# A four-stage image kernel pipelined over pairs: L3's first products moved among the last agg parts, its norms into the attention, offset convolutions split, Gram products one round later

### What is the reference?

```python
x = x + L0(gn(x))   # conv 1x3, depthwise 5x5 dilated, depthwise 1x5, and a Gram-matrix term (t3 = shifted x . x)
x = x + L1(gn(x))   # 1x1 qkv; agg = 1x1(depthwise 5x5(qkv)); linear attention on both; projection; batch norm
x = x + L2(gn(x))   # offsets = conv3x3(x); bilinear warp of x by the offsets
x = x + L3(gn(x))   # below
# L1, for the heads of qkv and of agg:
vk = einsum("bhdn,bhen->bhde", v1, relu(k)); out = einsum("bhde,bhen->bhdn", vk, relu(q))
out = out[:, :, :-1] / (out[:, :, -1:] + ATT_EPS)
# L3, per image, head and quarter fold:
centers = adpool(q)                                   # 2 x 2 pooled centres
cn = centers / clip(norm(centers), eps); xn = q / clip(norm(q), eps)
sim = sigmoid(beta + alpha * einsum("bmc,bnc->bmn", cn, xn))
sim = sim * (argmax over m)
cluster = (einsum("bmn,bnc->bmc", sim, v) + value_centers) / (sim.sum(-1) + 1)
patches = einsum("bmn,bmc->bnc", sim, cluster)        # then a 1x1 conv
```

### What was edited?

No operation is added or taken out; the order of calls changes on TensorE, ScalarE and VectorE. Normalisation 3, the means, centres, projections and dots of L3 and its norm rounds 0 and 1 move from the next step's head to the end of the body; norm rounds 2 to 4 stand ahead of `l1_att`. The centres' norms become a function of their own on TensorE. The second half of an offset convolution (`l2_off`) is called apart from the first. The Gram products (`dot`) run three rounds behind the transposes. On VectorE `l0_add` of block 0 stands ahead of the first warp step, and the taps (`l0_t8`) are dealt out anew.

```diff
--- before.py
+++ after.py
@@ -558,8 +558,10 @@
                 def rounds(n0, n1):
                     for n in range(n0, n1):
                         turn(n)
-                        if n >= 2:
-                            dot(n - 2)
+                        if n >= 3:
+                            dot(n - 3)
+                    if n1 == NG:
+                        dot(NG - 3)
 
                 return rounds
 
@@ -766,6 +768,8 @@
                 for im in range(2):
                     last = mm(b[0:HC, im * 16:(im + 1) * 16], wt["wc_im"][:, im, :], hbar_q, start=True, stop=True)
                 last.then_inc(vd.full.sem, 1)
+
+            def l3_centre_norms(v):
                 pe.wait_ge(ctr_sq.sem, ctr_sq.at(v))
                 pe.wait_ge(vd.free.sem, vd.free.at(v, VD.freed()))
                 b = VD.bank()
@@ -914,22 +918,19 @@
                     for c in range(4):
                         att_base(v, c)
                 if u is not None:
-                    l3_centres(u)
+                    for g in range(2, 5):
+                        l3_norm(u, g)
                 if v is not None:
                     for c in range(4, NCH):
                         att_base(v, c)
-                if u is not None:
-                    l3_through(u)
-                if v is not None:
                     l1_att(v)
                 if u is not None:
-                    l3_dots(u)
-                    for g in range(4):
+                    for g in range(5, 9):
                         l3_norm(u, g)
                 if p is not None:
                     gn0(p)
                 if u is not None:
-                    for g in range(4, 2 * NJ + 1):
+                    for g in range(9, 2 * NJ + 1):
                         l3_norm(u, g)
                 rounds = l0_convs(p) if p is not None else None
                 if p is not None:
@@ -958,18 +959,19 @@
                     l2_off(v, 0, 0)
                 if p is not None:
                     l0_turn_gram(p)
+                    l0_out(p, 0)
                 if v is not None:
                     l2_off(v, 0, 1)
                 if p is not None:
-                    l0_out(p, 0)
                     l0_out(p, 1)
                 if v is not None:
                     l2_off(v, 1, 0)
-                    l2_off(v, 1, 1)
                 if p is not None:
                     l0_out(p, 2)
                     l0_out(p, 3)
                     gn1(p)
+                if v is not None:
+                    l2_off(v, 1, 1)
 
             def body(p, v):
 
@@ -982,7 +984,8 @@
                         agg_qk(p, c)
                     if v is not None and c in OFF_AT:
                         l2_off(v, OFF_AT[c], 0)
-                        l2_off(v, OFF_AT[c], 1)
+                    if v is not None and c == NCH - 1:
+                        gn3(v)
                     if p is not None:
                         agg_v(p, c)
                         ends.append(A.n)
@@ -990,13 +993,24 @@
                             agg_vk(p, c - 2)
                         if c >= 1:
                             agg_turn(p, c - 1, ends[c - 1])
-                if v is not None:
-                    gn3(v)
+                    if v is not None and c in OFF_AT:
+                        l2_off(v, OFF_AT[c], 1)
                 if p is not None:
                     heads(p, 0)
                     agg_vk(p, NCH - 2)
+                if v is not None:
+                    l3_centres(v)
+                if p is not None:
                     agg_turn(p, NCH - 1, ends[NCH - 1])
+                if v is not None:
+                    l3_centre_norms(v)
+                if p is not None:
                     agg_vk(p, NCH - 1)
+                if v is not None:
+                    l3_through(v)
+                    l3_dots(v)
+                    l3_norm(v, 0)
+                    l3_norm(v, 1)
 
             def step(p, v, u):
                 head(p, v, u)
@@ -1203,12 +1217,11 @@
                 if v is not None:
                     heads(v, 1)
                 if u is not None:
-                    l3_centres(u)
-                    l3_norms(u, 0, 4)
+                    l3_norms(u, 2, 9)
                 if p is not None:
                     gn0(p)
                 if u is not None:
-                    l3_norms(u, 4, 2 * NJ)
+                    l3_norms(u, 9, 2 * NJ)
                     l3_roots(u)
                 if p is not None:
                     l0_convs(p)
@@ -1229,10 +1242,11 @@
                     l2_off(v, 0, 1)
                     l2_hats(v, 0)
                     l2_off(v, 1, 0)
+                    l2_hats(v, 1)
+                if p is not None:
+                    gn1(p)
+                if v is not None:
                     l2_off(v, 1, 1)
-                    l2_hats(v, 1)
-                if p is not None:
-                    gn1(p)
 
             def body(p, v):
 
@@ -1246,18 +1260,22 @@
                         agg_qk(p, c)
                     if v is not None and c in OFF_AT:
                         l2_off(v, OFF_AT[c], 0)
-                        l2_off(v, OFF_AT[c], 1)
+                    if v is not None and c == NCH - 1:
+                        gn3(v)
                     if p is not None:
                         agg_v(p, c)
                         if c >= 1:
                             agg_turn(p, c - 1)
+                    if v is not None and c in OFF_AT:
+                        l2_off(v, OFF_AT[c], 1)
                     if v is not None and c + 3 < NSUB:
                         l2_hats(v, c + 3)
-                if v is not None:
-                    gn3(v)
                 if p is not None:
                     heads(p, 0)
                     agg_turn(p, NCH - 1)
+                if v is not None:
+                    l3_centres(v)
+                    l3_norms(v, 0, 2)
 
             def step(p, v, u):
                 head(p, v, u)
@@ -1818,47 +1836,24 @@
 
             def head(p, v, u):
 
-                if u is not None:
-                    gn3(u)
-                if v is not None:
-                    heads(v, 0)
-                if u is not None:
-                    l3_means(u)
-                if v is not None:
-                    l1_kv(v, 1)
+                if v is not None:
                     heads(v, 1)
-                    att_base(v, 0)
-                    att_base(v, 1)
-                if u is not None:
-                    l3_centres(u)
-                if v is not None:
-                    att_base(v, 2)
-                    att_base(v, 3)
-                if u is not None:
-                    l3_centre_norms(u)
-                if v is not None:
-                    for c in range(4, NCH):
+                    for c in range(NCH):
                         att_base(v, c)
-                if u is not None:
-                    l3_centres_scaled(u)
-                    l3_through(u)
-                if v is not None:
                     l1_att(v)
-                if u is not None:
-                    l3_dots(u)
                 if p is not None:
                     gn0_stats(p)
                     gn0(p)
                     dve.wait_ge(h_ready[0].sem, h_ready[0].at(p))
-                    l0_t8(p, 0, 5)
+                    l0_t8(p, 0, 3)
                 if u is not None:
                     l3_norms(u)
                 if p is not None:
-                    l0_t8(p, 5, 7)
+                    l0_t8(p, 3, 5)
                 if u is not None:
                     l3_cosines(u)
                 if p is not None:
-                    l0_t8(p, 7, 9)
+                    l0_t8(p, 5, 9)
                 if u is not None:
                     l3_select(u)
                 if p is not None:
@@ -1881,23 +1876,25 @@
                     gn2(v)
                 if u is not None:
                     l3_out(u, 0, NCH)
-                if p is not None:
-                    l0_t8(p, 16, 17)
+                if v is not None:
+                    l2_low(v, 0)
+                if p is not None:
                     l0_gram(p)
                 if v is not None:
-                    l2_low(v, 0)
+                    l2_low(v, 1)
                 if p is not None:
                     l0_weights(p)
-                if v is not None:
-                    l2_low(v, 1)
-                if p is not None:
-                    l0_t8(p, 17, T8_DVE)
+                    l0_t8(p, 16, T8_DVE)
                     dve.sem_inc(t8_done.sem, 1)
                 if v is not None:
                     peak(v, 0)
+                if p is not None:
+                    l0_add(p, 0)
+                    l0_stats(p, 0, 2)
+                if v is not None:
                     l2_step(v, 0)
                 if p is not None:
-                    for r in range(len(BLOCKS)):
+                    for r in range(1, len(BLOCKS)):
                         l0_add(p, r)
                         l0_stats(p, 2 * r, min(2 * r + 2, NCH))
```

(21 more changed lines are left out.)

### What does the profiler show before the change?

How to read it: one execution, slowest core, us unless ns; L and a number is a source line. 1 busy time by engine, 2 the same in 40 slices (tenths; PEclk the granted TensorE clock), 3 DMA queues, 4 the chain that set the end, 5 groups by cost and what they waited for, 6 DMA issues and landing times.

```text
span 4295.7 us, 97303 instructions
## 1 busy us (share of the span) xinstructions
PE 3400.6 (79%) x40872; PEld 2160.1 (50%) x40872; DVE 3052.2 (71%) x5170; ACT 1537.9 (36%) x2289; POOL 108.2 (3%) x285
## 2 busy tenths in 40 slices
PE   3699479978898879978898988988899878987105
PEld 1266236654465646654455645655456545655004
DVE  6600769858796769957797678957797587952993
ACT  1121135413542235413452235513553235513321
POOL 0000000000000000000000000000000000000000
PEclk9899789978998699978999689977899698986656
DMA  1000000010001000020001000020001000010000
GB/s 41 1 2 22 29 1 2 17 49 16 2 3 51 16 16 2 4 64 16 2 2 51 16 16 2 3 65 16 1 3 35 33 16 2 3 50 16 0 1 30
DMA packets 27077, 76.94 MB, mean 18 GB/s; under 512 B 5600, under 2 KB 23392, under 8 KB 23392
## 3 DMA queue, kind: packets, MB, share of 16 engines
q1 hardware_dynamic: 26592, 70.26, 5.1%
HBM read 41.34 MB, written 16.06 MB: 13 GB/s over the span
## 4 chain that ended last, share of the span: by engine, by line
PE 64%; DVE 22%; issue 6%; ACT 4%; DMA 2%; SPq 1%; DVEq 0%; POOL 0%; ACTq 0%; POOLq 0%
PE bank L643 19%; PE bank L660 10%; DVE xP L1409 8%; PE bank L753 5%; PE bank L524 5%; PE bank L796 4%; DVE arena_v L1580 3%; PE bank L806 3%; DVE arena_v L1572 3%; PE bank L702 2%; PE bank L553 2%; PE bank L893 2%; PE bank L721 1%; PE bank L613 1%; PE bank L822 1%
## 5 line engine op out<-in xcount | busy, mean ns | idle before, releaser
L1572 DVE TENSOR_TENSOR arena_v<-arena_v,hr_f 128x392 f32<-128x392 f32 x1600 | 866.1, 561 | 71.2 <-ACT arena_v L1156 48.2
L643 PE MATMUL bank<-S,w_qk 64*128 64x448 f16 x8400 | 816.2, 351 | 3.5 <-ACT qa L1106 3.5
L1580 DVE TENSOR_TENSOR arena_v<-arena_v 128x392 f32<-128x392 f32 x1280 | 717.7, 561 | 3.3
L643 PEld LDWEIGHTS bank<-S,w_qk 64*128 64x128 f16 x8400 | 401.3, 93 | 403.7 <-issue 7.0
L1409 DVE SCALAR_TENSOR_TENSOR xP<-S,w_w_l,xP 128x3136 f32<-128x3136 f32 x160 | 557.4, 3484 | 32.8 <-ACT S L1031 24.5
L753 PE MATMUL bank<-h,w_off 64*128 64x385 f16 (+3 forms) x3456 | 341.7, 359 | 201.4 <-ACT off L1140 182.9
L660 PE MATMUL bank<-S,w_v 64*64 64x224 f16 x16800 | 422.5, 257 | 1.8 <-issue 1.6
L660 PEld LDWEIGHTS bank<-S,w_v 64*64 64x64 f16 x16800 | 406.3, 106 | 24.3 <-issue 24.1
L1152 ACT ACTIVATE arena_v<-off,hatk 128x392 f32<-128x392 f32 x640 | 334.9, 612 | 90.3 <-DVEq L1655 89.7
L753 PEld LDWEIGHTS bank<-h,w_off 64*128 64x128 f16 x3456 | 187.7, 103 | 355.9 <-issue 184.7
L1140 ACT ACTIVATE off<-bank,w_div 64x392 f32<-64x392 f32 x256 | 149.0, 582 | 425.3 <-PE bank L753 412.3
(11 more groups left out here) (205 smaller groups left out, 3897.2 us busy)
## 6 DMA issues: line engine op xcount, KB each, us to landing
S<-heads SPq DMA_DIRECT2D x112, 224.0 KB, 3.9
xP<-in_x SPq DMA_DIRECT2D x8, 1568.0 KB, 6.7
off<-xV SPq DMA_DIRECT2D x8, 1568.0 KB, 7.8
out<-off SPq DMA_DIRECT2D x8, 1568.0 KB, 5.2
heads<-qa SPq DMA_DIRECT2D x16, 196.0 KB, 2.2
hr_f<-in_off_l SPq DMA_DIRECT2D x1, 1152.0 KB, 5.3
p<-in_p_l SPq DMA_DIRECT2D x2, 112.0 KB, 3.0
w_w_l<-in_w_l SPq DMA_DIRECT2D x1, 192.0 KB, 2.3
```

The costliest lines, as they stand in the source:

```text
L643: last = mm(two[im], w_qk[ps, wl, t, :], st[ps, hl, RC * c + dy:RC * c + dy + RC, dx:dx + W], start=(t == 0 and n == 0), stop=(t == K5 * K ...
L1572: op((ky, kx, "m"), V.tensor_tensor(rc(out, W), rc(wx[:, kx, :], W), hr[:, r0 + ky:r0 + ky + SUBR, kx:kx + W], ALU.mult))
L1580: op((ky, kx), V.tensor_tensor(row, row, wtmps[:, kx % 2], ALU.add))
```

### How long did it take before?

| | |
|---|---|
| time, median of three | 4292.36 us |
| time of the profiled execution | 4297.51 us |
| span of the profiled execution | 4295.7 us |
| TensorE busy | 3400.6 us (79%) |
| VectorE busy | 3052.2 us (71%) |
| ScalarE busy | 1537.9 us (36%) |
| granted TensorE clock, mean | 0.857 of full |
| TensorE idle before L753, released by ScalarE's L1140 | 182.9 us in all |
| TensorE idle before L506 (statistics), released by VectorE's L1370 | 173.0 us in all |
| VectorE idle before L1483, released by ScalarE's L1119 | 268.8 us in all |
| chain that ended last | TensorE 64%, VectorE 22%, issue 6%, ScalarE 4% |

### Did it help?

The edit cost 1.6% of the run time.

The changed kernel takes 4361.77 us (median of 4 runs, 4359.07 to 4364.24) beside 4294.69 us for the kernel before in the same session: ratio 1.0159, 95% interval 1.0132 to 1.0187. It is slower by about 67 us, where 4242 us was forecast. The profiled execution took 4359.99 us.

The account below looks back on a forecast made before the run. The prediction took each period of about 490 us as one chain through VectorE's warp steps and TensorE, then a stretch of mutual waits; about -8 us a period, some -50 us over six and a half, gave 4242 us, range 4190 to 4305.

Parts of the forecast that it names:

- -8 us a step: Whole loop: the summed change per period, about -50 us over some six and a half periods; faster by over 0.5% given 0.68.
- the first warp 2 to 5 us later: Start of VectorE's warp steps: net of the L3 move, the first warp step comes 2 to 5 us later.
- the attention would end about 19 us later: Ahead of the second head product: dots about 7 us, two norm rounds about 6, centre exchange and waits about 6.
- The wait for the last warp: TensorE ahead of the last part: named as a wait, but given no size in the 19 us.
- The dots: L3's dots, now ahead of the second head product: about 7 us.
- The two norm rounds: L3's first two norm rounds, now ahead of the second head product: about 6 us, from 15 products in some 43 us.
- The centre exchange: L3's centres and their waits, now ahead of the second head product: about 6 us.
- the offset half could be put apart at no cost: First offset convolution on TensorE: one offset convolution was to fill the normalisation wait; no cost was given for the split.
- normalisation 1 would come about 10 us earlier behind the warp step: Behind the first warp step: normalisation 1 some 13 us earlier, less 3 for the earlier add of the first output block.
- the norms would no longer hold VectorE, and about 14 us would be won back behind the attention: Behind the attention: the 9.84 us norm wait vanishes, three norm rounds fill the 6.53 us wait; selection only about 5 us later.
- The strongest way to the other side: Ahead of the attention: exchange, dots and last-warp wait lie bare, its end 25 to 30 us later, about 4330 us; slower given 0.15.

### Why was the prediction wrong?

The main cause of the slower kernel is that L3's first products were moved ahead of the attention. With this move put back and all else kept, the kernel took 4260.8 us instead of 4361.8; the move alone, made in the kernel before, brought it to 4376.5 us (ratio 1.0206, 1.0180 to 1.0233), 88 us more. A second cause is the order of one offset convolution, which costs 69 us. With both put back the kernel took 4196.4 us (ratio 0.9778, 0.9753 to 0.9803), 92 us less than the kernel before in the same session: the rest of the change is a gain.

The forecast was 4242 us, from -8 us a step. Measured were +10.9 us a step. The -8 was itself the favourable end: the first warp 2 to 5 us later and normalisation 1 some 10 us earlier behind it give -8 to -5. The gap of 19 us lies in two steps of the reasoning, of about the same size, 9.7 and 9.5 us.

- **That the attention would end about 19 us later.** The sum was 7 us for the dots, 6 for two norm rounds, 6 for the centre exchange (centres, their norms and projections, with their waits), and nothing for TensorE's wait for the last warp, which was named. Counted from the last warp, the attention ended 28.7 us later (98.7 us against 70.0, means of five steps). All of this lies ahead of the second head product, which started 48.5 us after the last warp instead of 19.8; from there to the attention's end it took 50.2 us in both kernels. So norm rounds 2 to 4, set among the base heads, cost the attention nothing that shows; but they were over before the wait for the spread heads began, which was 9.94 us, not less than the 6.53 us of before. Term by term:
  - The wait for the last warp, put at nothing: 8.4 us. The first head product started 13.1 us after the last warp instead of 4.7. The chain ran last warp, statistics, 10 us of v products that depend on neither, first head product. With only the statistics product moved behind the v products the kernel took 4309.0 us, 53 us less: the v products are then done before the warps end, and the attention ends 6.8 us earlier.
  - The dots, put at 7 us: 12.5 us with their waits. They ran at a granted clock of 0.50: 6.16 us for 32 products that took 3.24 us before, when they followed the attention's products at once. In the kernel in which dots and two norm rounds stood behind the head's products, they took 3.24 us again, and the kernel 4312.8 us, 49 us less. The page TensorE: Matmul & The Clock Gate of the Trainium skill, in its section on the HAM clock gate, says that the array runs at 1.2 GHz when it has been idle and at 2.4 when busy. The trace agrees here: these two levels are the 0.50 and 1.00 of the rows, and the dots' slow rows come after waits of 2.00 and 2.77 us for small VectorE steps.
  - The two norm rounds, put at 6 us: 6.6 us, of which 1.9 us were a pause with nothing to wait for.
  - The centre exchange, put at 6 us: only 1.2 us, as most of it fell into time in which TensorE had stood still before (6.12 us).
- **That the offset half could be put apart at no cost.** This was the step I missed altogether. I had the first warp 2 to 5 us later in absolute terms, owing to the attention, and nothing behind normalisation 2; there it comes 9.5 us later (52.0 us against 42.5). On TensorE output block 0 stands between the two halves of the first offset convolution, 12.3 us of products (1547.62 to 1559.93); ScalarE can't make the first warp's hats before the second half. With this one call put back the kernel took 4292.4 us, 69 us less.
- **That normalisation 1 would come about 10 us earlier behind the warp step.** The size was right, and hidden by the step above: with the offset half in its old place the stretch from normalisation 2 to 1 is 85.6 us instead of 96.3, so 10.7 us. In the changed kernel it showed only 3.0. The forecast gave it to the early add of block 0 and to an offset half that fills the normalisation's wait; VectorE's wait of 9.68 us for the third block is indeed gone. No kernel had the early add alone, so its share is not shown.
- **That the norms would no longer hold VectorE, and about 14 us would be won back behind the attention.** Right: that wait fell from 9.84 to 2.08 us, and the stretch from normalisation 0 to 2 from 93.1 to 77.4, 15.7 us. It is less than the 31.5 us lost ahead of it, which is why the move doesn't pay.
- **The strongest way to the other side** was that the centre exchange, the dots and the wait for the last warp lie bare ahead of the attention, whose end then comes 25 to 30 us later, with 4330 us. That holds for the dots and the wait, and the 28.7 us lie in it; the centre exchange was mostly covered. The 4330 us were too low, as this way too lacked the offset order. The chance of 0.15 for a slower kernel was far too small: the whole sum of -8 us hung on the 19 us, and 9.7 us more on them turn the sign.

What stays open: how the L3 move's cost, some 15 us a step, splits. Putting back the statistics alone shortened the step by 6.1 us, taking dots and two rounds from ahead of the second head product by 4.1; the two were not run together, and the centre exchange alone was not measured. In whole time they were worth 53 and 49 us, so the second is worth more than its 4.1 us a step say: in the profiled runs it also won 10.6 us in the stretch from normalisation 3 to 0 of the step ahead of the five, and 13.8 us in the last step but one, which the means leave out.

### What carries over to other kernels?

Before work is put into a pipeline as filler, find the engine's hole at that very place and price the filler at the clock that it will get there. In this kernel 19 us of dots and rounds ahead of the second head product were simply added to the chain; three rounds that ran beside another engine's work cost nothing; and 22.3 us put into a hole of some 10 us gave back 5.6 of the 14.3 us won ahead of it. What a move saves behind may be half of what it costs ahead (15.7 against 31.5 us). In a fixed queue look at each moved instruction from both sides: what must come before it (a statistics product that waits for another engine's end held up 10 us of independent products behind it), and who waits for what now stands behind it (12 us of output block ahead of one offset half cost 8 to 9 us a step). An idle time that shrinks or grows says little by itself: 12.47 and 5.53 us of waiting at the same place went with the same length of the stretch.

### What did the runs show of the hardware?

The granted clock of TensorE stayed low through work that kept it wholly busy. Windows over norm rounds (float32, 224 and 4 columns), first the kernel before, then the changed kernel behind the attention and behind its next wait:

```profile
1411.00:1453.50 42.50, 42.02 (x170) 36.80 (x169) 22.53 (x19) 11.88 (x16) 0.00 (x0) 0.50 0.00 1
```

```profile
1434.90:1442.00 7.10, 6.78 (x50) 5.92 (x49) 1.31 (x2) 2.52 (x4) 1.48 (x5) 1.00 0.51 184
1453.00:1465.50 12.50, 12.02 (x53) 10.91 (x52) 10.46 (x3) 2.95 (x6) 0.00 (x0) 0.50 0.00 1
```

In the first, TensorE is busy 42.02 of 42.50 us and has 0.50 throughout; the rounds that follow the attention's products with no wait have 1.00, and those behind the next wait 0.50 again. So such rounds cost about half as much there as behind the wait (50 products in 6.78 us of busy time, against 53 in 12.02); what in the rounds keeps the clock down these runs don't tell. Here the rule of the Trainium skill that was drawn on above (TensorE: Matmul & The Clock Gate, the section on the HAM clock gate), the faster clock for a busy array, and the row differ, and the row decides.
